# First two stages rebuilt; scale rows moved into attention's last unit, two bias items' stores and the second unit's queries into attention's beginning

**Profiler page.** One profiled execution on the slowest core, in us unless ns is written; L12 is line 12 of the kernel. 1 busy time (PEld: TensorE's weight loads), 2 busy tenths in 40 slices (PEclk: granted clock), 3 DMA queues, 4 the chain that ended last, 5 costly groups with the idle time before them and its releaser, 6 DMA issues. The chain is left out here.

```text
span 829.5 us, 14667 instructions
## 1 busy us (share of the span) xinstructions
PE 748.2 (90%) x5544; PEld 386.6 (47%) x5544; DVE 716.5 (86%) x987; ACT 575.8 (69%) x995; POOL 451.6 (54%) x293
## 2 busy tenths in 40 slices
PE   4898537559999999999999999999999999989995
PEld 2565336424444444444444444444444444346773
DVE  7999798698889888999998988899899889239996
ACT  1333335437778878888787878877888778878775
POOL 5777784268384664847374746648373344512330
PEclk9999878799999999999999999999999999999997
DMA  7686577998949394957859393949678030022422
GB/s 196 190 240 218 190 203 259 375 224 170 176 90 209 74 209 75 218 110 160 166 118 207 81 209 75 214 81 207 120 151 177 14 121 8 28 102 83 152 95 77
DMA packets 65354, 125.90 MB, mean 152 GB/s; under 512 B 9571, under 2 KB 45508, under 8 KB 57340
## 3 DMA queue, kind: packets, MB, share of 16 engines
q1 hardware_dynamic: 57252, 111.84, 58.3%
q10 hardware_dynamic: 8032, 13.13, 4.5%
HBM read 85.53 MB, written 34.60 MB: 145 GB/s over the span
## 5 line engine op out<-in xcount | busy, mean ns | idle before, releaser
L1189 DVE TENSOR_REDUCE at_neg_max<-at_r_ps 128x1 f16<-128x1024 f32 x384 | 450.2, 1216 | 49.9 <-PE at_r_ps L1040 49.2
L1138 ACT ACTIVATE at_probs<-at_s_ps 128x512 f32<-128x512 f32 x768 | 412.8, 599 | 102.3 <-PE at_s_ps L1061 100.5
L1061 PE MATMUL at_s_ps<-op_mix_q,op_mix_k 128*128 128x512 f16 x768 | 261.6, 383 | 1.6 <-ACT at_probs L1138 1.6
L1040 PE MATMUL at_r_ps<-op_mix_k,op_mix_q 128*128 128x256 f16 (+1 forms) x1920 | 234.5, 253 | 16.5 <-DVE at_neg_max L1189 10.1
L1073 PE MATMUL at_o_ps<-at_probs,op_v_u 128*32 128x512 f32 x1536 | 204.1, 604 | 0.0
L1040 PEld LDWEIGHTS at_r_ps<-op_mix_k,op_mix_q 128*128 128x128 f16 x1920 | 154.7, 99 | 93.7 <-DVE at_neg_max L1189 23.6
L951 POOL COPY op_mix_q<-op_mix_q 2x4096 f16<-2x4096 f16 x48 | 171.5, 3600 | 1.5
L1061 PEld LDWEIGHTS at_s_ps<-op_mix_q,op_mix_k 128*128 128x128 f16 x768 | 74.4, 97 | 170.3 <-issue 88.0
L227 POOL MEMSET op_mix_q<- 2x10240 f32 x11 | 94.9, 8628 | 24.9 <-PE at_o_ps L1073 24.8
L955 POOL TENSOR_TENSOR at_o_sb<-at_o_sb,at_inv_rows 128x512 f32<-128x512 f32 x23 | 29.5, 1281 | 132.1 <-DVE at_inv_rows L1213 130.9
L948 POOL COPY op_mix_q<-op_mix_q 2x1024 f16<-2x1024 f16 x24 | 24.9, 1036 | 74.1 <-ACT op_mix_q L1145 67.8
(11 more groups left out here) (147 smaller groups left out, 703.3 us busy)
## 6 DMA issues: line engine op xcount, KB each, us to landing
op_mix_q<-qk_parts SPq DMA_DIRECT2D x40, 640.0 KB, 9.9
op_mix_q<-bias_parts SPq DMA_DIRECT2D x120, 120.0 KB, 9.8
op_mix_q<-bias_parts SPq DMA_DIRECT2D x72, 128.0 KB, 9.7
qk_parts<-op_mix_q SPq DMA_DIRECT2D x24, 256.0 KB, 2.4
v_rows<-pr_v_st SPq DMA_DIRECT2D x8, 768.0 KB, 4.1
op_mix_k<-qk_parts SPq DMA_DIRECT2D x48, 128.0 KB, 13.2
op_v_u<-v_rows SPq DMA_DIRECT2D x12, 512.0 KB, 13.9
op_mix_q<-bias_parts SPq DMA_DIRECT2D x24, 256.0 KB, 10.0
```

The lines of the kernel that those rows point to most:

```text
L1040: last = pe.matmul(r_ps[count % RRING][:, first // GROUP, first % GROUP:first % GROUP + n], mix_q[owner.buf][:, variant, j, qt * P:(qt + 1 ...
L1061: pe.matmul(s_ps[use % SRING][:, :], mix_k[unit.buf][:, j, keys], mix_q[unit.buf][:, ops.VARIANT_OF[kt], j, queries], start=True, stop=Tru ...
L1138: act.activation(probs[n % PRING][:, j, :], s_ps[use % SRING][:, :], ACT.Exp).then_inc(s_taken, 1)
L1189: dve.tensor_reduce(neg_max[half][:, j // 2, t, j % 2:j % 2 + 1], r_ps[count % RRING][:, :, :].rearrange("p h t -> p (h t)"), AX_X, ALU.ma ...
```

**Starting point.**

| what | value |
|---|---|
| median of 3 runs | 831.4 us |
| the profiled execution's own time, and its span | 831.27 us, 829.5 us |
| granted TensorE clock, mean | 0.967 |
| stage one, 0 to 95.4 us: PE / DVE / ACT / POOL busy | 75.4 / 82.0 / 30.4 / 69.7 us |
| stage two, 102.7 to 158.2 us: PE / DVE / ACT / POOL busy | 31.3 / 48.7 / 27.8 / 28.1 us |
| stage two, DMA | 0.83 busy, 257 GB/s |
| first instruction of stage two, of stage three | 102.5 us, 161.6 us |
| last DMA issue of SyncE in stage two | 155.38 to 160.99 us |
| DMA queues q1 (SyncE), q10 (ScalarE) | 111.84 MB, 13.13 MB |

**Reference program.**

```python
x = x + conv(_ln_c(x), ...)          # x: (4, 32, 32, 192)
    q, k, v = heads(x @ W + b)       # 12 heads of 16
    attn = q @ k.T / 4 + rel_bias_h[..., None] + rel_bias_w[..., None, :]
    out  = softmax(attn) @ v @ Wp + bp
t = t + ffn(_ln_t(t), ...)           # 192 -> 768 -> 192, weights and activations rounded to 4 bits
    xq, wq1 = round(clip(x / mean(alpha_a1))), round(clip(w1 / alpha_w1))
    h  = clip(gelu(xq @ wq1.T * alpha_w1 * mean(alpha_a1) + b1), -10, 10)
    x2 = round(clip(h / mean(alpha_a2))) @ wq2.T * alpha_w2 * mean(alpha_a2) + b2
```

**Modification.** Stage one: the normalisation moves from VectorE to ScalarE (one scale and bias per token), the Newton step from VectorE to GpSimd; the low part of the third chunk moves from GpSimd to VectorE; ScalarE takes the turned tokens after the second chunk; the quantising of the weights is spread over groups 2 to 7; the block ends without a wait for the stores. Stage two: all stores go through SyncE's queue, items 0, 1, 2 and 5 in the stage, items 3 and 4 at the start of attention, ahead of the second unit's queries, which move there too; two staging buffers change places. The scale rows of the second feed-forward product are made in attention's last unit.

```diff
 phase_project
-    dve.wait_ge(pow_done, g.n + 1)             # DVE normalise(g): newton steps and
-    last = dve.tensor_scalar(x_n[g.s][:, t, :], x_g[:, t, :], mv[:, t, 0:1], rs[:, 1, t:t + 1], ALU.subtract, ALU.mult)
+    # POOL inverse_std(g): neg_mean, var_eps, pow, then
+    pool.tensor_tensor(out=r1, in0=r0, in1=r0, op=ALU.mult).then_inc(newton, 1)
+    pool.tensor_tensor(out=r2, in0=r1, in1=var_eps[g.s][:, :], op=ALU.mult).then_inc(newton, 1)
+    pool.tensor_scalar(r1, r2, -0.5, 1.5, ALU.mult, ALU.add).then_inc(newton, 1)
+    pool.tensor_tensor(out=r2, in0=r1, in1=r0, op=ALU.mult).then_inc(rstd_made, 1)
+    pool.tensor_tensor(out=r1, in0=neg_mean[g.s][:, :], in1=r2, op=ALU.mult).then_inc(inv_made, 1)
+    # ACT normalise(g)
+    last = act.activation(x_n[g.s][:, t, :], x_in[g.s][:, t, :], ACT.Identity, bias=rstd[g.s][:, 1, t:t + 1], scale=rstd[g.s][:, 2, t:t + 1])
...
-    for c in range(3):                          # POOL low parts
+    for c in range(2):
...
+    dve.tensor_tensor(parts[g.s][:, 2, 1, :], full[g.s][:, 2, :], parts[g.s][:, 2, 0, :], ALU.subtract).then_inc(third_lo_done, 1)
     if g.n == INVERT_AT_GROUP:
         prepare.invert(dve)
+        prepare.mean_steps(dve)
+        prepare.invert_steps(dve)
+    if g.n in QUANTISE_AT:
+        prepare.quantise(dve, *QUANTISE_AT[g.n])
     if g.last:
-        prepare.quantise(dve, 0)
-        prepare.quantise(dve, 1)
+        tables.make_low(dve, LOW_AT_END)
...
-    if not g.last:
-        take_turned(g.after(1))
+    if c == 1 and not g.last:
+        take_turned(g.after(1))
+    if g.n + 2 < GROUPS:
+        normalise(g.after(2))
...
-    for s in range(2):
-        sp.wait_ge(stored[s], 16 * per_group * (GROUPS // 2))
 phase_rel_bias
+    ops.wait_spread(pool); ops.wait_stored(pool)    # before turn_queries(0)
+    ops.wait_spread(pe)                             # before the first item
     # SyncE
+    ops.wait_stored(sp)
     ops.load_first_q(sp, 0)
     ops.load_kv(sp, 0, 0)
-    ops.load_hot(sp, tables.hot_a, tables.hot_b, tables.parity)
+    store(0); ops.load_hot(sp, *hot, 0, 4)
+    store(1); ops.load_hot(sp, *hot, 4, 6)
+    store(2); ops.load_hot(sp, *hot, 6, 8)
     sp.wait_ge(prepare.quantised, 2)
-    sp.wait_ge(prepare.scaled, 1)
     ...
     ops.load_bias(sp, 0, 0)
-    sp.wait_ge(mm_done, first_item_pair * chunks)
-    sp.wait_ge(q_turned, 2 * BATCH)
-    ops.load_first_q(sp, 1)
+    store(5)
     # ScalarE
-    if ch == 0 and i > 0:
-        store(i - 1)
-    store(len(work) - 1)
     # VectorE
-    if i == SCALES_AFTER:
-        prep.scales(dve)
-    TURN_AFTER, FINISH_AFTER = (3, 4), (4, 5)
-    HIGH_LEFT, LOW_LEFT = (7,), (6, 7)
-    SCALES_AFTER, SPREAD_AFTER = 0, {3: (1, 2), 4: (3, 4)}
+    TURN_AFTER, FINISH_AFTER = (2, 4), (3, 5)
+    HIGH_LEFT, LOW_LEFT = (7,), (7,)
+    SPREAD_AFTER = {4: (1, 2), 5: (3, 4)}
+    stage = ops.stage[::-1] + [stage2]
 phase_attention
     # SyncE
+    for i in (3, 4):
+        ops.store_bias(sp, i, ops.stage[1 - i % 3])
+    ops.load_first_q(sp, 1)
     ops.copy_hot(sp)
     ops.load_kv(sp, 0, 1)
...
     # VectorE
+    if unit.last and n == SCALES_AT:
+        wt.scale_rows(dve)
+        wt.divide_bias(dve)
+        for part in range(3):
+            wt.split_bias(dve, part)
...
+    pool.wait_ge(wt.scaled, 1)
     ffn_in.inverse_std(pool, FIRST, wt.inv_a1)
```

More of the change, by code:

```diff
@@ L142 @@
     N_HOT = 10
+    PARTS_STORES, PARTS_SPREADS = 4, 6
+    WORK = [(0, 0), (0, 1), (1, 0), (1, 1), (2, 0), (2, 1)]
     assert MAX_ROW % SLOT == 0 and B_AT + 2 * (BLK - 1) == P
@@ L169, in __init__, with store_bias, wait_stored, wait_spread @@
         self.bias_stored = [self.sem(f"bias_stored{i}") for i in range(3)]
-        self.image0_stored = self.sem("image0_stored")
+        self.image0_stored = [self.sem(f"image0_stored{i}") for i in range(2)]
+        self.parts_stored, self.parts_spread = ([self.sem(f"{n}{s}") for s in range(2)] for n in ("parts_stored", "parts_spread"))
+    def store_bias(self, sp, i, stage):
+        quad, t = self.WORK[i]
+        first = 1 if quad == 0 else 0
+        dst = self.bias_dram.rearrange("(b g) h t r q -> g h t r b q", g=NQUAD)
+        if first:
+            for part in range(2):
+                sp.dma_start(dst[quad, part, t][:, 0:first, :], stage[:, part, 0:first, :]).then_inc(self.image0_stored[i], 16)
+        for part in range(2):
+            sp.dma_start(dst[quad, part, t][:, first:, :], stage[:, part, first:, :]).then_inc(self.bias_stored[i % len(self.bias_stored)], 16)
+    def wait_stored(self, eng):
+        for stored in self.parts_stored:
+            eng.wait_ge(stored, 16 * self.PARTS_STORES * (GROUPS // 2))
+    def wait_spread(self, eng):
+        for spread in self.parts_spread:
+            eng.wait_ge(spread, 16 * self.PARTS_SPREADS * (GROUPS // 2))
     def make_consts(self, pool, hot_a, hot_b, parity):
@@ L199, in make_consts, with load_hot @@
         pool.nop().then_inc(consts, 1)
-    def load_hot(self, sp, hot_a, hot_b, parity):
+    def load_hot(self, sp, hot_a, hot_b, parity, begin, end):
         sp.wait_ge(self.consts, 3)
+        pieces = []
         for pair in range(QUAD // 2):
             for half in range(2):
-                dst = self.mix_k[0][self.MAX_ROW:self.B_AT, 2 * pair:2 * pair + 2, half * GROUP:(half + 1) * GROUP]
-                sp.dma_start(dst, parity[:, :, :]).then_inc(self.hot_out, 16)
-        rows = []
+                pieces.append((self.mix_k[0][self.MAX_ROW:self.B_AT, 2 * pair:2 * pair + 2, half * GROUP:(half + 1) * GROUP], parity[:, :, :]))
         for part in range(2):
-            rows += [(slice(self.A_AT + part, self.MAX_ROW, 2), hot_a, BLK), (slice(self.B_AT + part, P, 2), hot_b, BLK - 1)]
-        for at, hot, n in rows:
-            sp.dma_start(self.mix_k[0][at, :, :], hot[0:n, :].unsqueeze(1).to_broadcast([n, QUAD, SEQ])).then_inc(self.hot_out, 16)
+            for at, hot, n in ((slice(self.A_AT + part, self.MAX_ROW, 2), hot_a, BLK), (slice(self.B_AT + part, P, 2), hot_b, BLK - 1)):
+                pieces.append((self.mix_k[0][at, :, :], hot[0:n, :].unsqueeze(1).to_broadcast([n, QUAD, SEQ])))
+        for dst, src in pieces[begin:end]:
+            sp.dma_start(dst, src).then_inc(self.hot_out, 16)
     def load_zeros(self, sp, parity):
@@ L488, in phase_project @@
         rstd = [ph.sb(f"rstd{s}", [P, 3, TILES], F32) for s in range(2)]
+        neg_mean = [ph.sb(f"neg_mean{s}", [P, TILES], F32) for s in range(2)]
         full = [ops.full_area[:, s * 3 * GROUP:(s + 1) * 3 * GROUP].rearrange("p (c t) -> p c t", c=3) for s in range(2)]
@@ L499, in phase_project @@
         x_loaded = [ph.sem(f"x_loaded{s}") for s in range(2)]
-        stored = [ph.sem(f"stored{s}") for s in range(2)]
+        stored, spread = ops.parts_stored, ops.parts_spread
         stats_done, aggr_done, eps_done, pow_done = (ph.sem(n) for n in ("stats_done", "aggr_done", "eps_done", "pow_done"))
[L502 to L505, removed]
+        newton, inv_made, rstd_made, xn_done, xt_ready, t_done = (ph.sem(n) for n in ("newton", "inv_made", "rstd_made", "xn_done", "xt_ready", "t_done"))
+        qk_done, v_done, f32_done, hi_done, lo_done, third_lo_done, v_out = (
+            ph.sem(n) for n in ("qk_done", "v_done", "f32_done", "hi_done", "lo_done", "third_lo_done", "v_out"))
+        INVERT_AT_GROUP, LOW_AT_END = 1, 6
+        QUANTISE_AT = {2: (0, 0), 3: (0, 1), 4: (0, 2), 5: (1, 0), 6: (1, 1), 7: (1, 2)}
         TABLE_HIGH_AT = {1: 0, 2: 1, 3: 2, 4: 3, 5: 4, 6: 5, 7: 6}
         TABLE_LOW_AT = {2: 0, 3: 1, 4: 2, 5: 3, 6: 4, 7: 5}
-        n_weights, per_group = 10, 10
+        n_weights, per_group, spread_per_group = 10, ops.PARTS_STORES, ops.PARTS_SPREADS
         block = ph.block()
@@ L530, in emit @@
                     sp.wait_ge(hi_done, g.n * 3 + c + 1)
-                    sp.wait_ge(lo_done, g.n * 3 + c + 1)
+                    if c < 2:
+                        sp.wait_ge(lo_done, g.n * 2 + c + 1)
+                    else:
+                        sp.wait_ge(third_lo_done, g.n + 1)
                     dst = qk_dram[bass.ds(image, 1), c, :, :, g.s * GROUP:(g.s + 1) * GROUP]
@@ L536, in emit @@
                             sp.dma_start(ops.q_parts[quad][part * QC:(part + 1) * QC, bass.ds(image, 1), g.s * GROUP:(g.s + 1) * GROUP],
-                                         parts[g.s][half * QC:(half + 1) * QC, c, part:part + 1, :]).then_inc(stored[g.s], 16)
+                                         parts[g.s][half * QC:(half + 1) * QC, c, part:part + 1, :]).then_inc(spread[g.s], 16)
                 sp.wait_ge(v_out, g.n + 1)
@@ L554, in inverse_std @@
                 pool.wait_ge(aggr_done, g.n + 1)
+                pool.tensor_scalar(neg_mean[g.s][:, :], meanvar[g.s][:, :, 0], -1.0, None, ALU.mult).then_inc(eps_done, 1)
                 pool.tensor_tensor(out=var_eps[g.s][:, :], in0=meanvar[g.s][:, :, 1], in1=eps[:, :], op=ALU.add).then_inc(eps_done, 1)
-                pool.wait_ge(eps_done, g.n + 1)
```

(126 more changed lines are left out.)

64 lines of the change are left out of this document (14 added, 50 removed).

**After the run.** Run time went down by 1.4%.

The changed kernel takes 820.02 us, the median of 4 runs (818.06 to 820.63), against 831.15 us before; the ratio is 0.986, with a 95% interval of 0.9831 to 0.9889. The forecast was 813 us, in a range of 804 to 822. The profiled execution of the changed kernel took 818.06 us, its span is 816.2 us against 829.5 us; the traces therefore have to account for 13.3 us, two more than the medians.

What follows compares the result with a forecast made beforehand. TensorE was to bound stage one, SyncE's queue to end stage two, and full DMA transfers to give part back in attention; the first exponential 18 us earlier gave 831.4 - 18 = 813 us, range 804 to 822.

Steps and rivals of the forecast that it cites:

- TensorE becomes the bound of stage one at some 9.4 us a group, 7 us less over eight groups: Stage one: normalisation and Newton steps leave VectorE, so the 10.3 us group period falls to some 9.4 us, saving 7 us.
- The longer way to the first normalised tokens costs 1 us: Start of stage one: the first normalised tokens now pass through GpSimd and ScalarE, taking 1 us off the gain.
- About 5 us stay behind the last matmul of stage one: End of stage one: quantising is spread over groups; about 5 us of VectorE and queue work stay behind the last matmul.
- near 93 us: Start of stage two: predicted near 93 us, 9 to 10 us earlier than before.
- SyncE's queue ends stage two, after about 45 us: Stage two: stores share SyncE's queue with 18 bias loads; it ends the stage after about 45 us instead of 59.
- The deferred stores hold the second unit's queries back by some 20 us, and the first exponential comes 31 to 33 us after attention's start: Attention's start: 4.2 MB of stores and item 5's 2.1 MB precede these queries; first exponential after 31 to 33, not 26 us.
- The scale rows in attention's last unit cost nothing: Attention's last unit: the scale rows fall where VectorE has no more rows to reduce, so they cost nothing.
- where 14 were said: Stage two's length: about 45 us instead of 59, with attention starting near 138 us, 23 us earlier.
- where about 5.5 were said: Attention's start to first exponential: 31 to 33 us expected instead of 26, giving part of the gain back.
- where none was: After the first exponential: the rest of attention keeps its pace and the moved scale rows cost nothing.

**Why the prediction was right in direction and seven microseconds too low.**

Main cause of the measured outcome: the rebuilt stage one brings about half of the gain, and a stage two freed of both VectorE's scale rows and 4.2 MB of stores brings the other half. Stage two begins 5.6 us earlier and is 10.1 us shorter (49.0 us instead of 59.1), the first exponential then comes 3.7 us later after attention's start, and the rest changes by 1.3 us: 13.3 us between the spans, 11.1 us between the medians. With only the rebuilt stage one kept, and the scale rows, stores and queries back in stage two, the kernel took 824.83 us, 5.4 us less than the kernel before in the same set of runs (830.24 us). The other part of the gain needs both moves at once. Moving the scale rows alone (stores and queries left in stage two) gave 823.97 us, 0.9 us less, which lies within the spread of the two; moving the stores and queries alone gave 828.86 us, 4 us worse than not moving them; moving both gave 820.02 us. The reason is SyncE's single queue, on which stores now stand ahead of the bias loads that the first unit needs. With VectorE late by the scale rows, that queue waited 10.7 us for one item; without the scale rows it waits 0.6 us. And with the scale rows out of the way, the moved stores shorten the issuing: the first unit's 18 bias loads took 14.1 us to issue, and 25.5 us with all stores back on ScalarE's queue inside stage two. How much of that comes from the one queue and how much from storing two items later was not separated.

The forecast said 813 us, from 18 us of gain. Step by step:

- *TensorE becomes the bound of stage one at some 9.4 us a group, 7 us less over eight groups.* The mechanism was right in the main: 9.26 us a group, without gaps between most groups. The gain was 5.8 us, since the old period of 10.3 us was read off one group, and the average of the eight was 9.98 us. VectorE had not set the pace in all of them: three groups had taken 8.0 to 8.9 us, and there was next to nothing to gain.
- *The longer way to the first normalised tokens costs 1 us.* It cost 3.0 us. GpSimd's last small step released ScalarE at 9.75 us, where VectorE had started to normalise at 8.66 us (1.1 us more); ScalarE normalises in 1.86 us instead of VectorE's 1.25 us (0.6 us); and the term left out was ScalarE's table load, 1.28 us, now behind the wait for GpSimd.
- *About 5 us stay behind the last matmul of stage one.* It was 6.7 us, against 9.5 us before. With the two points above, stage two started near 97 us and not near 93 us: 5.6 us of gain where 9.5 were said, a shortfall as large as that of stage two.
- *SyncE's queue ends stage two, after about 45 us.* Right in mechanism, 49.0 us in size. Its issuing ran almost without a gap to 145.4 us, 8 us beyond VectorE's last work. In the kernel before, this queue had stood 8.2 us for the stores of image 0 and 6.6 us for the scale rows; both waits are gone. One part of the excess is two small constant loads (the zero rows, 40 KB each) that took 5.35 us to issue with the stores in flight, where they had taken 1.62 us before.
- *The deferred stores hold the second unit's queries back by some 20 us, and the first exponential comes 31 to 33 us after attention's start.* They landed after 20.0 us, and the exponential came after 29.8 us: right in mechanism, 1.2 us below the stated span. What the step did not see is that this wait was no cost of its own: with the queries loaded ahead of the stores the first exponential came 3.3 us earlier and the kernel still took 820.28 us, because TensorE then stood 2.7 us, most likely for the second unit's bias, and ran on at a granted clock of 0.50 for the next two microseconds. There SyncE's queue issued without a gap and the transfer engines were full (0.98 busy from 145.8 to 190 us), so the order in the queue only chose who waited. Which of the two held the loads back is open, but full transfer engines alone do not: with nine of the first unit's bias loads issued by ScalarE as well, the second unit's loads were issued 4.2 us earlier, the engines were as busy, and no such stall was left.
- *The scale rows in attention's last unit cost nothing.* Right. They took VectorE from 696.29 to 707.65 us, and from the first exponential to the first residual of the feed-forward stage it is 535.5 us, 536.1 us before, and 535.5 us with these rows put back into stage two.

The two shortfalls, 3.9 us in stage one and 3.9 us in stage two (10.1 us of gain where 14 were said), are partly offset by 3.1 us in the last two stretches (3.7 us lost where about 5.5 were said, and 1.3 us gained where none was); against the medians another 2.2 us are missing, mostly since the profiled execution was the fastest of the changed kernel's four. That 3.1 us went the other way was luck: without them the time would have been about 823 us (an estimate, 820.02 + 3.1), just outside the stated range of 804 to 822.

That issuing and transferring are two bounds is seen from giving nine of the first unit's 18 bias loads to ScalarE's queue: attention started 3.4 us earlier, and the first maxima did not (147.4 us instead of 146.7 us), as the transfer engines went from 0.78 busy to full (1.03) between 132.4 and 142.5 us. The Trainium skill, in "DMA: Bandwidth & Descriptors", section "Issuing engines are not separate DMA queues", says that initiating on several engines only saves the sequencer's time, since all run on the same 16 engines; these runs agree. The kernel took 817.01 us with it, and 816.84 us with the queries ahead of the stores as well; against the changed kernel the intervals of the ratios overlap, so this gain is likely and not settled.

**What to carry to other kernels.**

Where one queue carries both stores and the loads that the next stage waits for, each store in it makes that stage wait for the engine that fills the store; take the work off that engine first, or the move costs more than it brings. Deferring bytes shortens a stage only up to the next point where data are needed: add up issuing time and bytes separately, up to the second consumer and not only the first. And a period should be averaged over all groups before a saving is multiplied by their number.

**What the runs showed of the hardware that was not expected.**

- Issuing a load is not a constant: eight bias loads of 120 to 128 KB took SyncE 5.98 us when few stores were in flight, and 11.2 to 12.1 us while ScalarE's queue stored at the same time (transfer engines 1.00 and 1.05 busy, 351 and 388 GB/s). Full transfer engines alone did not slow it: in the changed kernel, the second unit's eight loads took 6.37 and 5.97 us at 1.11 and 1.01 busy, with 236 and 188 GB/s.
- A small VectorE instruction grew nearly tenfold next to a GpSimd copy. In attention's last unit a 128 x 192 multiply with both inputs in on-chip memory (SBUF) took 3.48 us where a subtraction of the same shape took 0.36 us a moment later. Timelines of VectorE and of GpSimd in the changed kernel:

```profile
698.51 3.48 DVE L1393 TENSOR_TENSOR at_scale_rows<-at_scale_rows 128x192 f32<-128x192 f32 x1
702.02 3.55 DVE L1397 TENSOR_SCALAR at_scale_rows<-at_scale_rows 128x192 bf16<-128x192 f32 x1
...
705.84 0.36 DVE L1400 TENSOR_TENSOR at_scale_rows<-at_scale_rows 128x192 f32<-128x192 f32 x1
```

```profile
698.18 7.27 POOL L987 COPY op_mix_q<-op_mix_q 2x4096 f16<-2x4096 f16 x2
```

  The two long instructions, 698.51 to 705.57 us, last about as long as GpSimd's two copies, 698.18 to 705.45 us; the same conversion as the second took 0.26 us right after. The Trainium skill, in "SBUF — State Buffer", section "Who interferes with whom", calls the port pair that the two engines share an exclusive lock: whichever issues first has it for its whole instruction and the other fully blocks. The trace agrees, as each of the two lasts about as long as one of the copies (some 3.6 us). Here it cost nothing, as VectorE had no more rows to reduce.
